# A cross attention whose softmax runs over the heads, rewritten: scores made twice on TensorE, a pipeline over three batches, and 1/sum as exp(-ln(sum)) on ScalarE

## The chip, the cores and the metric

The kernel runs on one core of a Trainium2 chip. The metric is the device time of one execution, in microseconds (us). The kernel has twelve stages, one after the other; the change touches one of them, the eleventh.

## What is computed

A stack of four layers, each with a self attention, a cross attention and a feed-forward part, every one followed by a residual add and a layer norm. The changed part is the cross attention of the last layer, called `l3x` in the kernel, with 8 batches, 256 queries and 256 keys per batch, 256 features and 16 heads of 16:

```python
energy = jnp.einsum('bhqd,bhkd->bhqk', Q, K) / scale
energy = jnp.where(mask == 0, NEG_INF, energy)
attention = jax.nn.softmax(energy, axis=1)
x = jnp.einsum('bhqk,bhkd->bhqd', attention, V)
```

The softmax is taken over axis 1, the heads. So maximum and sum over the heads are elementwise operations between sixteen 256x256 tiles, and a masked pair of query and key gives every head the share 1/16.

## The kernel before

All twelve stages keep the residual stream `x_res` in SBUF. A stage is one block of five programs, one for each engine, each in an order written out by hand, and semaphores hold them together. Scores lie transposed, keys on the partitions, so a head of a batch is a tile of 128x512 (two halves of 128 keys, 256 queries each).

In `l3_cross_stage` of before, one batch goes like this. TensorE makes 16 heads of scores (line 2720), with the sign turned over, so that the maximum is a minimum. The heads lie in slots of 32 rows with zeros, all 128 rows contract (`kt` holds zeros outside a head's own rows). ScalarE copies each head from PSUM to SBUF (2792). VectorE keeps a running minimum over pairs of heads (2852) and folds it to `low` (2855). GpSimd subtracts `low` from twelve heads (2667) and VectorE from the last four (2843). ScalarE takes exp of each (2799). VectorE sums over the heads (2852 again), folds the sum (2833), takes its reciprocal (2835), and multiplies by "not masked" (2838, `share`). In the batch after, VectorE multiplies each head by `share` (2829), and TensorE contracts with the values (2735), after a term for the masked pairs from `unif` (2729). TensorE also projects queries, keys and values (2706, 2711, 2712) for a batch that comes two later and makes the output (2752, 2753); VectorE adds the output to `x_res` (2865) and takes the statistics for the layer norm (2868).

The order of ScalarE and VectorE within a batch comes from a table of times (`copies`, `exps`, `mins`, `sums`, `probs`, `second`) that is sorted. The stages `l0x`, `l1x`, `l2a`, `l2x` and `l3a` are another function, `attention16_stage`, in which the heads lie packed and a score matmul contracts 32 rows only (lines 539 and 581), with an added table in bf16 (592).

Of the kernel before, what the change touches and what calls it, by code (L numbers as in the profile page):

```python
# [1366 lines left out]
def pack_attention(out, name, wq, wk, wv, wo, d, heads=16, kv_heads=16, bq=None, bk=None, bv=None, bo=None):  # L1367
# [47 lines left out]
def pack(i):  # L1415
# [1151 lines left out]

def l3_cross_stage(core, name, after):
# [10 lines left out]
    with ExitStack() as ctx:
# [16 lines left out]
        ps_proj = [ps(f"ps_proj{i}", [P, 2, S]) for i in range(2)]
        ps_s = [ps(f"ps_s{i}", [P, QT, S]) for i in range(2)]
        ps_o = [ps(f"ps_o{i}", [P, 2, S]) for i in range(2)]
        ps_y = ps("ps_y", [P, QT, DM])
        mask_loaded, mask_begun, mask_used = sem("mask_loaded"), sem("mask_begun"), sem("mask_used")  # L2600
        tables_ready, mask_made = sem("tables_ready"), sem("mask_made")
        xb_ready, proj_done, proj_taken = sem("xb_ready"), sem("proj_done"), sem("proj_taken")
        s_done, s_taken, low_done, exp_done = sem("s_done"), sem("s_taken"), sem("low_done"), sem("exp_done")
# [9 lines left out]
        at = (14.4, 16.2, 18, 22, 23.7, 27.5, 29.2, 33, 36.5, 38.5)
        second = [(t, *item) for t, item in zip(at, SECOND)]
        copies = [(0.9 * (h + 1), "copy", h) for h in range(HEADS)]

        own = list(range(HEADS - TAIL, HEADS))
        begun = {h: 17.5 + 0.6 * i for i, h in enumerate(own)} | {h: 18.5 + 1.2 * (h + 1) for h in range(HEADS - TAIL)}
        nth = {h: i for i, h in enumerate(own + list(range(HEADS - TAIL)))}
        subs = [(16, "sub", h) for h in own]  # L2620
        exps = [(begun[h], "exp", h) for h in range(HEADS)]
        mins = [(0.9 * (h + 1) + 0.6, "min", h) for h in range(3, HEADS, 2)]
        probs = [(14.5 + 0.5 * h, "prob", h) for h in range(HEADS)]
        sums = [(begun[h] + 0.7, "sum", h) for h in range(1, HEADS, 2) if h != own[1]] + [(40, "share", 0)]

        def turns(eng, turn):

            with eng.Fori(0, B // 2 - 1) as g:
                for par in range(2):
                    turn(g * 2 + par, par, 2)  # L2630
            for b in range(B - 2, B):
                turn(b, b % 2, B - 1 - b)
# [13 lines left out]
        def _(pool):  # L2646
            def bring(b, first=False):

                if not first:
                    pool.wait_ge(proj_taken, b * NG + 2)  # L2650
                pool.tensor_copy(xb[:, :, :], core.x[:, bass.ds(b * QT, QT), :])
                pool.tensor_copy(ct[:, :, :], core.ctx_t[:, :, bass.ds(b * S, S)])
                pool.drain().then_inc(xb_ready, 1)

            def masks(b, par):
                pool.wait_ge(mask_loaded, b * 16 + 16)
                pool.wait_ge(pv_done, (b + 1) * NQ)
                pool.sem_inc(mask_begun, 1)
                pool.tensor_scalar(unif[par][:, :, :], mask_i[:, :, :], 0.0, 1.0 / HEADS, ALU.is_equal, ALU.mult)
                pool.drain().then_inc(mask_used, 1)  # L2660
                pool.sem_inc(mask_made, 1)
# [445 lines left out]
```

## Time and profile before

| what | value |
|---|---|
| median of 3 runs (lowest to highest) | 3537.04 us (3536.06 to 3547.45) |
| the profiled execution: its time, its span | 3542.63 us, 3540.9 us |
| mean granted TensorE clock over the span | 0.89 of full speed |
| stage `l3x`, from its first instruction to its last | 2972.64 to 3442.53 us |

The profile is of one execution. The span runs from the first instruction to the last, and about 1.7 us of the execution's time lie outside it. Stages do not overlap but for the load of the next stage's weights, so a change in the length of stage `l3x` shows in full in the time. A "record" of TensorE in a row is half of an f32 matmul of the program: each f32 matmul shows as two.

### The profile page before, as it was taken

The numbers are of one execution on the slowest core, as the hardware profiler recorded it, in microseconds if no ns is written. First come the engines' busy times: TensorE is split into PE (matmuls) and PEld (weight loads), VectorE is DVE, ScalarE is ACT, GpSimd is POOL, SyncE is SP. The second block draws the span as 40 slices with busy tenths as digits, with TensorE's granted clock in tenths as the row PEclk, the third lists the DMA queues.
The fourth block names the chain that finished last, engine by engine and source line by source line (L and its number), as shares of the span: only waits on it lengthen the run. The fifth ranks groups of instructions, "written<-read, shape, count | busy, mean of one in ns | idle before, by whom it ended". The sixth has DMA issues, their size and how long they took to land. (4 is left out here: it accounts for less than half of the span.)

```text
span 3540.9 us, 60049 instructions
## 1 busy us (share of the span) xinstructions
PE 2874.7 (81%) x20602; PEld 2069.9 (58%) x20664; DVE 1954.8 (55%) x5928; ACT 1427.6 (40%) x3306; POOL 459.0 (13%) x415
## 2 busy tenths in 40 slices
PE   6998897795799988965778879827997897789875
PEld 5776564695566665643545656525775665556542
DVE  2555555103255564568876755553223564898974
ACT  5775443021266555531115435412221334555523
POOL 0000111000000001000001021130101201553430
PEclk9999998556899999997889989958999998899985
DMA  2000100131200000010010000000100000000000
GB/s 93 1 0 27 42 18 1 72 143 48 103 1 1 0 1 28 0 37 1 0 41 1 0 9 1 0 32 1 51 26 1 22 0 10 6 3 6 3 1 24
DMA packets 25813, 75.69 MB, mean 21 GB/s; under 512 B 10923, under 2 KB 12210, under 8 KB 20918
## 3 DMA queue, kind: packets, MB, share of 16 engines
q1 hardware_dynamic: 25654, 73.67, 5.7%
q8 instruction: 87, 1.43, 0.2%
q14 instruction: 72, 0.59, 0.1%
HBM read 71.57 MB, written 2.10 MB: 21 GB/s over the span
## 5 line engine op out<-in xcount | busy, mean ns | idle before, releaser
L2546 DVE SCALAR_TENSOR_TENSOR x_res<-l2f_ps_y,l2f_by_e,x_res 128x256 f32<-128x256 f32 x128 | 56.0, 479 | 235.5 <-PE l2f_ps_y L2402 235.5
L2667 POOL TENSOR_TENSOR l3x_e<-l3x_e,l3x_low 128x512 f32<-128x512 f32 x96 | 163.4, 1738 | 138.1 <-DVEq L2856 138.1
L1293 DVE CUSTOM_DVE_ANT_0 l1a_s_sb<-l1a_ps_s,causal 128x128 f32<-128x128 f32 (+1 forms) x256 | 76.0, 353 | 135.2 <-PE l1a_ps_s L1147 135.0
L2735 PE MATMUL l3x_ps_o<-l3x_e,l3x_v 128*32 128x256 f32 x512 | 101.5, 431 | 51.2 <-DVE l3x_e L2829 51.1
L2829 DVE TENSOR_TENSOR l3x_e<-l3x_e,l3x_share 128x512 f32<-128x512 f32 x128 | 140.1, 1150 | 0.8
L2852 DVE TENSOR_TENSOR arena<-l3x_e,arena 128x1024 f32<-128x1024 f32 x96 | 120.2, 1252 | 35.2 <-ACT l3x_e L2792 25.3
L2720 PE MATMUL l3x_ps_s<-l3x_qt,l3x_kt 128*128 128x256 f32 x512 | 120.6, 396 | 5.8 <-ACT l3x_v L2775 5.8
L819 DVE CUSTOM_DVE_ANT_0 l0x_masked<-l0x_pair,l0x_table 128x256 f32<-128x256 f32 x256 | 90.8, 420 | 61.4 <-PE l0x_pair L539 60.9
L819 DVE CUSTOM_DVE_ANT_0 l1x_masked<-l1x_pair,l1x_table 128x256 f32<-128x256 f32 x256 | 90.7, 420 | 59.3 <-PE l1x_pair L539 59.0
L1283 DVE TENSOR_TENSOR l0a_s_sb<-l0a_s_sb,causal 128x512 f32<-128x512 f32 x64 | 44.8, 699 | 135.8 <-ACT l0a_s_sb L1224 135.8
L1238 ACT ACTIVATE l1a_p_sb<-l1a_s_sb,l1a_row_min 128x128 f32<-128x128 f32 (+1 forms) x256 | 112.5, 443 | 0.2
L2720 PEld LDWEIGHTS l3x_ps_s<-l3x_qt,l3x_kt 128*128 128x128 f32 x512 | 89.7, 192 | 36.5 <-ACT l3x_e L2792 12.7
L2792 ACT ACTIVATE l3x_e<-l3x_ps_s 128x512 f32<-128x512 f32 x128 | 76.5, 597 | 75.4 <-PE l3x_ps_s L2720 75.4
L2735 PEld LDWEIGHTS l3x_ps_o<-l3x_e,l3x_v 128*32 128x32 f32 x512 | 39.8, 118 | 108.4 <-DVE l3x_e L2829 81.7
L2799 ACT ACTIVATE l3x_e<-l3x_e 128x512 f32<-128x512 f32 x128 | 73.2, 621 | 57.6 <-DVE l3x_e L2843 55.4
L2402 PE MATMUL l2f_ps_y<-l2f_out_part,l2f_put 128*128 128x256 bf16 x768 | 89.7, 280 | 7.3 <-POOLq L2328 4.9
L823 DVE TENSOR_REDUCE l2x_peak<-l2x_pair 128x4 f32<-128x1024 f32 x64 | 75.4, 1220 | 36.0 <-PE l2x_pair L539 34.6
L2367 PE MATMUL l2f_ps_x<-l2f_pick,l2f_x_part 128*128 128x256 bf16 x768 | 88.1, 278 | 8.0 <-DVEq L2539 8.0
L819 DVE CUSTOM_DVE_ANT_0 l3a_masked<-l3a_pair,l3a_table 128x128 f32<-128x128 f32 (+1 forms) x256 | 73.7, 353 | 30.6 <-PE l3a_pair L539 30.2
L1236 ACT ACTIVATE l0a_p_sb<-l0a_s_sb 128x128 f32<-128x128 f32 (+1 forms) x256 | 89.0, 352 | 3.3 <-DVE l0a_s_sb L1283 2.4
L2367 PEld LDWEIGHTS l2f_ps_x<-l2f_pick,l2f_x_part 128*128 128x128 bf16 x768 | 75.9, 100 | 20.6 <-issue 10.5
L2402 PEld LDWEIGHTS l2f_ps_y<-l2f_out_part,l2f_put 128*128 128x128 bf16 x768 | 75.7, 100 | 20.8 <-POOLq L2328 5.3
(728 smaller groups left out, 7263.0 us busy)
## 6 DMA issues: line engine op xcount, KB each, us to landing
l0f_w<-in_l0f_w_first SPq DMA_DIRECT2D x16, 1024.0 KB, 6.6
l0f_w<-in_l0f_w_second SPq DMA_DIRECT2D x8, 1024.0 KB, 5.7
l2f_wd<-in_l2f_wd SPq DMA_DIRECT2D x8, 768.0 KB
arena<-in_l0f_w_slot SPq DMA_DIRECT2D x2, 2048.0 KB, 7.7
arena<-in_l2f_wu SPq DMA_DIRECT2D x4, 682.0 KB
arena<-in_l2a_rpb SPq DMA_DIRECT2D x1, 2144.0 KB
l2a_rpb_t<-in_l2a_rpb_t SPq DMA_DIRECT2D x1, 2144.0 KB, 8.9
x_res<-in_x_tiles SPq DMA_DIRECT2D x1, 2048.0 KB, 7.3
```

The source lines that it names most:

```text
L819: last = dve.tensor_tensor_reduce(masked[:, 2 * half + j, cols], src[:, j, cols], tab, 1.0, -3e38, ALU.add, ALU.max, peak[t % 2][:, i, at: ...
L1236: last = act.activation(to, src, ACT.Exp, scale=a.softcap, accum_out=total)
L1238: last = act.activation(to, src, ACT.Exp, scale=-1.0, bias=row_min[:, t % RING, j, i:i + 1], accum_out=total)
L1293: last = dve.tensor_tensor_reduce(s_sb[t % 2][:, j, cols], ps_s[j][:, cols], core.causal[:, i, 0:KEYS[i]], 1.0, 3e38, ALU.add, ALU.min, ro ...
L2367: mm = pe.matmul(ps_x[:, f, :], x_part[:, i, t, f * P:(f + 1) * P], pick[j][:, t, :], start=t == 0 and i == 0, stop=t == NT - 1 and i == 2)
L2402: mm = pe.matmul(ps_y[k % 2][:, i, :], put[j][:, 2 * k + i, s, :], out_part[:, n, s, :], start=s == 0 and n == 0, stop=s == ST - 1 and n == 2)
L2667: pool.tensor_tensor(at, at, low[:, :, :], ALU.subtract).then_inc(sub_done, 1)
L2720: mm = pe.matmul(ps_s[h % 2][:, k, :], kt[:, h // PC, h % PC, k * P:(k + 1) * P], qt[:, h // PC, :], start=True, stop=True)
L2735: mm = pe.matmul(out[j * SL:(j + 1) * SL, 0, :], v[par][:, k, h, :], e[par][:, h, k, :], start=False, stop=k == QT - 1, skip_group_check=True)
L2792: act.activation(e[1 - par][:, n, :, :], ps_s[n % 2][:, :, :], ACT.Copy).then_inc(s_taken, 1)
L2829: dve.tensor_tensor(at, at, share[:, :, :], ALU.mult).then_inc(prob_done, 1)
L2852: dve.tensor_tensor(to, src[:, h - 1:h + 1, :, :], (src[:, h - 3:h - 1, :, :] if h == first else to), op)
```

## The change

The same function, rewritten after the manner of `attention16_stage`.

- The heads lie packed, eight to a chunk of 128 features. A group is four heads; four groups (t = 0 to 3) make a batch. A score matmul contracts 32 rows (`head_scores`); the four heads of a group lie on four different sets of 32 rows and write four PSUM banks.
- The scores are made twice. The first time (`"s"`) VectorE takes the maximum over the heads straight from PSUM (`raise_top`; the first half group is copied to `top` by ScalarE). `split_top` folds it and splits it into two bf16 parts. The second time (`"u"`) TensorE makes the same scores again, adds minus both parts with bf16 matmuls against minus the identity (`less_top`), and ScalarE takes exp from PSUM, two heads at a time.
- 1/sum is ScalarE's Ln, then exp of minus that, in place on `total`. The reciprocal of VectorE, the copies of the scores, and the subtractions of GpSimd and VectorE are gone.
- The loop is a pipeline of 11 turns over three batches: turn m makes the maximum of batch m, the exponentials of batch m-1 and the values of batch m-2 (its last group one turn later, with the output). The six banks of `pairs` go round as `HEAD_PAIRS` says; the ring of projections as `HEAD_RING` says: each user waits until the one before was taken.
- The packing of the weights changes on the host accordingly. Nothing outside the stage changes.

The core of the diff:

```diff
+HEAD_OPS = [(kind, t) for t in range(4) for kind in ("s", "u")]
+HEAD_PAIRS = dict(zip(HEAD_OPS, [(1, 0), (2, 1), (0, 2), (1, 0), (2, 1), (0, 2), (1, 0), (1, 2)]))
+HEAD_RING = [("xt", -1), ("v", 1), ("y", 3), ("kq0", -1), ("kq1", -1)]
...
+            def project_v(m):
+                ring_free(m, "v")
+                pe.wait_ge(v_brought, m)
...
+            def output(m):
+                ring_free(m, "y")
+                pe.wait_ge(o_taken, 2 * (m - 2))
...
+            def head_scores(kind, t, par):
+                c, h = t // 2, t % 2
+                for j in range(PC):
+                    rows = slice(j * SL, (j + 1) * SL)
+                    out = pairs[HEAD_PAIRS[kind, t][j // 2]][:, j % 2, :]
+                    for k in range(QT):
+                        mm = pe.matmul(out[:, k * S:(k + 1) * S], kz[par][rows, c, k * P:(k + 1) * P], qz[par][rows, c, h, :],
+                                       start=k == 0 or kind == "s", stop=kind == "s", skip_group_check=kind == "u")
...
+            def less_top(m, par, t):
...
+                if t == 0:
+                    pe.wait_ge(parts_ready, n + 1)
...
+                for half in range(2):
+                    banks_free(m, ("u", t), half)
+                head_scores("u", t, 1 - par)
+                for half in range(2):
                     for j in range(2):
...
+                        to = pairs[HEAD_PAIRS["u", t][half]][:, j, :]
+                        for part in (high_part, low_part):
+                            mm = pe.matmul(to, minus[:, :], part[1 - par][:, :], start=False, stop=part is low_part,
+                                           skip_group_check=True)
+                    mm.then_inc(u_done, 1)
...
+            def turn(m, par):
+                for t in range(GROUPS):
+                    less_top(m, par, t)
+                    if t == 0 and of_batch(m, -1):
+                        ring_free(m, "xt")
+                        pe.wait_ge(x_brought, m + 1)
+                        turn_x(xb)
+                    if t == 1 and of_batch(m, 3):
+                        output(m)
+                    if t >= 2 and of_batch(m, -1):
+                        project(m, t - 2)
+                    if t < 3 and of_batch(m, 0):
+                        scores(m, par, t + 1)
+                    if t == 3 and of_batch(m, -1):
+                        scores(m + 1, 1 - par, 0)
+                    values(m, par, t)
+                    if t == 0 and of_batch(m, 1):
+                        project_v(m)
...
+                    if t == 0 and of_batch(m, 2):
+                        act.wait_ge(total_ready, m - 1)
+                        act.activation(total[:, :], total[:, :], ACT.Ln)
+                        act.drain()
+                        act.activation(total[:, :], total[:, :], ACT.Exp, scale=-1.0)
+                        act.drain().then_inc(share_ready, 1)
+                    if t == 0 and of_batch(m, -1):
+                        take_x(m + 1)
...
-            def meet(items, b, par):
...
-                    if kind == "prob":
-                        at = e[par][:, h, :, :]
-                        dve.tensor_tensor(at, at, share[:, :, :], ALU.mult).then_inc(prob_done, 1)
...
-                        dve.reciprocal(share[:, :, :], share[:, :, :])
...
-                    if kind == "sub":
-                        at = e[1 - par][:, h, :, :]
-                        dve.tensor_tensor(at, at, low[:, :, :], ALU.subtract).then_inc(own_sub_done, 1)
...
+            def raise_top(t, half):
+                dve.tensor_tensor(top[:, :, :], pairs[HEAD_PAIRS["s", t][half]][:, :, :], top[:, :, :], ALU.max).then_inc(s_taken, 1)
...
+            def reduce_group(m, par, t):
...
+                dve.drain()
+                if of_batch(m, 0):
+                    dve.wait_ge(s_done, m * GROUPS + t + 1)
+                    if t > 0:
+                        raise_top(t, 0)
+                if found:
+                    n, tt, g = found
+                    ep = e[1 - par if t >= 1 else par]
+                    dve.wait_ge(exp_done, g * 2 + 2)
+                    dve.tensor_tensor(total_pair[:, :, :] if tt == 0 else total_new[:, :, :], ep[:, tt * PC:tt * PC + 2, :],
+                                      ep[:, tt * PC + 2:tt * PC + 4, :], ALU.add)
+                dve.drain()
+                if of_batch(m, 0):
+                    if t == 0:
+                        dve.wait_ge(first_taken, m + 1)
+                    raise_top(t, 1)
+                if found and tt > 0:
+                    dve.tensor_tensor(total_pair[:, :, :], total_pair[:, :, :], total_new[:, :, :], ALU.add)
+                if of_batch(m, 0) and t == 3:
+                    split_top(m, par)
+                if found and tt == 3:
+                    dve.drain()
+                    dve.tensor_tensor(total[:, :], total_pair[:, 0, :], total_pair[:, 1, :], ALU.add)
+                    dve.drain().then_inc(total_ready, 1)
...
+            def turn(m, par):
+                for t in range(GROUPS):
+                    reduce_group(m, par, t)
+                    normalise(m, par, t)
...
+                    if t == 1 and of_batch(m, 3):
+                        add(m)
```

Where instructions stand, first on VectorE in the middle of a batch of before. The rows begin at the twelve-head part of the table's order; `arena` is here the running pair of minima or sums.

```order
L2843 TENSOR_TENSOR l3x_e<-l3x_e,l3x_low 128x512 x4
L2829 TENSOR_TENSOR l3x_e<-l3x_e,l3x_share 128x512 x8
L2850 REGISTER_ALU
L2852 TENSOR_TENSOR arena<-l3x_e 128x1024
L2829 TENSOR_TENSOR l3x_e<-l3x_e,l3x_share 128x512 x3
L2852 TENSOR_TENSOR arena<-l3x_e,arena 128x1024
L2829 TENSOR_TENSOR l3x_e<-l3x_e,l3x_share 128x512
L2852 TENSOR_TENSOR arena<-l3x_e,arena 128x1024 x5
L2833 TENSOR_TENSOR l3x_share<-arena 128x512
L2835 RECIPROCAL l3x_share<-l3x_share 128x512
L2837 REGISTER_ALU
L2838 SCALAR_TENSOR_TENSOR l3x_share<-l3x_unif,l3x_share 128x512
```

VectorE now, the end of quarter t = 0 and quarter t = 1 of a turn in the loop (`l3x_total` is the sum over heads, 2958 is `raise_top`, 2972 and 2980 the sums over heads, 3011 the multiplication by `share`):

```order
L2980 TENSOR_TENSOR arena<-arena 128x1024
L2985 TENSOR_TENSOR l3x_total<-arena 128x512
L3011 TENSOR_TENSOR l3x_e<-l3x_e,l3x_share 128x1024 x2
L2965 REGISTER_ALU
L2958 TENSOR_TENSOR arena<-l3x_pair,arena 128x1024
L2971 ISA
L2972 TENSOR_TENSOR arena<-l3x_e 128x1024
L2958 TENSOR_TENSOR arena<-l3x_pair,arena 128x1024
L3007 SCALAR_TENSOR_TENSOR l3x_share<-l3x_unif,l3x_total 128x512
L3011 TENSOR_TENSOR l3x_e<-l3x_e,l3x_share 128x1024 x2
L3016 ISA
L3016 TENSOR_TENSOR x_res<-l3x_ring,x_res 128x512
```

The heads are taken two at a time, the reciprocal is gone, and a turn's add of the output (3016) stands behind quarter t = 1 in VectorE's queue, ahead of the next `raise_top`.

TensorE of before, from the projection of the values to the first score matmul of the next batch:

```order
L2712 MATMUL l3x_ps_proj<-arena,ones_row 128x256
L2711 MATMUL l3x_ps_proj<-arena,l3x_ct 128x256 x2
L2712 MATMUL l3x_ps_proj<-arena,ones_row 128x256
L2748 ISA
L2752 MATMUL l3x_ps_y<-arena,l3x_ot 128x256 x4
L2753 MATMUL l3x_ps_y<-arena,ones_row 128x256
L2752 MATMUL l3x_ps_y<-arena,l3x_ot 128x256 x4
L2753 MATMUL l3x_ps_y<-arena,ones_row 128x256
L2716 ISA
L2718 ISA
L2720 MATMUL l3x_ps_s<-l3x_qt,l3x_kt 128x256 x2
```

TensorE now, from the scores of t = 1 in quarter t = 0 to the second making of the scores in quarter t = 1 (2843 are the values, 2772 and 2773 the projection of the values, 2821 the bf16 matmuls):

```order
L2791 MATMUL l3x_pair<-l3x_qz,l3x_kz 128x256 x8
L2840 ISA
L2843 MATMUL l3x_ps_o<-l3x_e,l3x_v 32x256 x8
L2723 REGISTER_ALU
L2772 MATMUL l3x_ring<-arena,l3x_ctv 128x256 x2
L2773 MATMUL l3x_ring<-arena,ones_row 128x256
L2772 MATMUL l3x_ring<-arena,l3x_ctv 128x256 x2
L2773 MATMUL l3x_ring<-arena,ones_row 128x256
L2737 REGISTER_ALU
L2741 REGISTER_ALU
L2791 MATMUL l3x_pair<-l3x_qz,l3x_kz 128x256 x8
L2821 MATMUL l3x_pair<-l3x_high_part,l3x_minus 128x512
```

The projection of the values now stands between two groups of scores, so the second making of t = 1 is queued behind it.

ScalarE now, from the second half of the exponentials of t = 0 on (2882 is the copy of the transposed input out of the ring, 2909 the copy of an attention output, 2894 that of the values):

```order
L2918 REGISTER_ALU
L2920 ACTIVATE l3x_e<-l3x_pair 128x1024
L2939 ACT_TABLE_LOAD
L2939 ACTIVATE l3x_total<-l3x_total 128x512
L2941 ACT_TABLE_LOAD
L2941 ACTIVATE l3x_total<-l3x_total 128x512
L2881 REGISTER_ALU
L2882 ACTIVATE l3x_xt<-l3x_ring 128x512
L2906 REGISTER_ALU
L2909 ACTIVATE l3x_ot<-l3x_ps_o 128x256
L2894 ACTIVATE l3x_v_all<-l3x_ring 128x512
L2896 ACTIVATE l3x_v<-l3x_ring 128x16x16 x2
```

Two loads of function tables stand around Ln in each turn, and the copy 2882, which empties the ring for the projection of the values, is queued behind them. Before, the stage had neither Ln nor a load.

## Rows read from the trace of the kernel before

**Rows 1.** Busy time of each engine in one batch of `l3x` (windows).

```profile
core 0: us, PE busy (x) PEld busy (x) DVE busy (x) ACT busy (x) POOL busy (x), PEclk, DMA share, GB/s
3091.90:3146.04 54.14, 47.22 (x214) 30.49 (x213) 49.22 (x42) 30.03 (x59) 24.85 (x16) 0.97 0.02 5
```

**Rows 2.** Timeline of VectorE in `l3x`: start, duration, engine, line, count.

```profile
3080.58 1.23 DVE L2852 TENSOR_TENSOR arena<-l3x_e,arena 128x1024 f32<-128x1024 f32 x1
3081.72 0.68 DVE L2829 TENSOR_TENSOR l3x_e<-l3x_e,l3x_share 128x512 f32<-128x512 f32 x1
3082.49 6.42 DVE L2852 TENSOR_TENSOR arena<-l3x_e,arena 128x1024 f32<-128x1024 f32 x5
3088.99 0.94 DVE L2833 TENSOR_TENSOR l3x_share<-arena 128x512 f32<-128x512 f32 x1
3090.00 3.35 DVE L2835 RECIPROCAL l3x_share<-l3x_share 128x512 f32<-128x512 f32 x1
...
3120.33 11.34 DVE L2829 TENSOR_TENSOR l3x_e<-l3x_e,l3x_share 128x512 f32<-128x512 f32 x8
...
3420.33 9.70 DVE L2829 TENSOR_TENSOR l3x_e<-l3x_e,l3x_share 128x512 f32<-128x512 f32 x16
```

**Rows 3.** Timeline of GpSimd in `l3x`, with its longest group.

```profile
3087.75 1.64 POOL L2651 COPY l3x_xb<-x_res 128x512 f32 x1 [11.96 <-ACT l3x_v L2775]
3109.65 20.27 POOL L2667 TENSOR_TENSOR l3x_e<-l3x_e,l3x_low 128x512 f32<-128x512 f32 x12 [16.87 <-DVEq L2856]
```

**Rows 4.** Timeline of TensorE in `l3x`; the row with a colon is a window, columns as above.

```profile
3024.41 2.07 PE L2711 MATMUL l3x_ps_proj<-arena,l3x_ct 128*128 128x256 f32 x4 [6.60 <-ACT l3x_kt L2783]
3024.40:3029.50 5.10, 5.09 (x10) 2.85 (x10) 2.25 (x3) 3.28 (x6) 5.10 (x4) 0.50 0.00 0
...
3083.44 1.13 PE L2711 MATMUL l3x_ps_proj<-arena,l3x_ct 128*128 128x256 f32 x4
3091.90 14.80 PE L2720 MATMUL l3x_ps_s<-l3x_qt,l3x_kt 128*128 128x256 f32 x64
```

**Rows 5.** Timeline of TensorE in `l0x` and `l2x`, full granted clock.

```profile
452.00 0.81 PE L592 MATMUL l0x_pair<-l0x_table_t,l0x_ident_b 128*128 128x512 bf16 x3 [0.16 <-issue]
452.65 0.38 PE L605 MATMUL l0x_ps_om<-ident,l0x_peak 128*128 128x128 f32 x2
454.02 1.17 PE L539 MATMUL l0x_pair<-l0x_kz,l0x_qz 32*128 32x256 f32 x16 [0.55 <-ACT l0x_pt L758]
455.12 1.09 PE L556 MATMUL l0x_ps_om<-l0x_pt,l0x_v 128*32 128x256 f32 x16
...
2185.67 1.17 PE L539 MATMUL l2x_pair<-l2x_kz,l2x_qz 32*128 32x256 f32 x16 [1.25 <-issue]
```

**Rows 6.** ScalarE: exp of two heads, exp of one, a table load.

```profile
452.85 1.94 ACT L758 ACTIVATE l0x_pt<-l0x_pair 128x1024 f32<-128x1024 f32 x2 [0.80 <-PE l0x_pair L592]
...
L2799 ACT ACTIVATE l3x_e<-l3x_e 128x512 f32<-128x512 f32 x128 | 73.2, 621 | 57.6 <-DVE l3x_e L2843 55.4 <-POOL l3x_e L2667 1.8
...
1868.53 1.28 ACT L758 ACT_TABLE_LOAD   x1
1869.83 1.19 ACT L758 ACTIVATE l2a_pt<-l2a_biased 128x536 f32<-128x536 f32 x2
```

**Rows 7.** VectorE reading PSUM, 128x1024, in `l2x` (groups).

```profile
L823 DVE TENSOR_REDUCE l2x_peak<-l2x_pair 128x4 f32<-128x1024 f32 x64 | 75.4, 1220 | 36.0 <-PE l2x_pair L539 34.6 <-issue 1.1
```

**Rows 8.** Both ends of `l3x` (timeline).

```profile
2972.64 0.35 SPq L62 DMA_DIRECT2D arena<-in_l3f_win  x1
2977.26 1.09 PE L2701 MATMUL l3x_ps_proj<-ident,l3x_xb 128*128 128x128 f32 x4 [8.85 <-DVEq L2873]
2979.19 5.33 PE L2706 MATMUL l3x_ps_proj<-l3x_xt,arena 128*128 128x256 f32 x16 [0.84 <-ACT l3x_xt L2772]
...
3441.79 0.74 DVE L143 TENSOR_SCALAR x_res<-x_res,l3x_mv,l3x_rstd 128x256 f32<-128x256 f32 x2 [1.16 <-POOL l3x_rstd L158]
```

**Rows 9.** A drain of ScalarE behind two copies (one line's instructions).

```profile
L2439 ACTq DRAIN  x8: 1099/1101/1101, 2438.5 to 2712.3; - x8
```

More of the change, by code:

```diff
@@ L2597, in l3_cross_stage @@
[L2597 to L2603, printed above, removed]
@@ L2613, in l3_cross_stage @@
[L2613 to L2621, printed above, removed]
@@ L2622, in l3_cross_stage @@
[L2622 to L2632, printed above, removed]
+        xb, xt, ct, ctv = sb("xb", [P, QT, DM]), sb("xt", [P, FC, S]), sb("ct", [P, FC, S]), sb("ctv", [P, FC, S])
@@ new lines, in l3_cross_stage, with turns, known, of_batch @@
+        stats_ready, rstd_ready = sem("stats_ready"), sem("rstd_ready")
+        def turns(eng, turn, rounds=2):
+            for m in range(3):
+                turn(m, m % 2)
+            with eng.Fori(0, rounds) as g:
+                for j in range(2):
+                    turn(g * 2 + (3 + j), (3 + j) % 2)
+            for m in range(3 + 2 * rounds, B + 3):
+                turn(m, m % 2)
+        def known(m):
+            return isinstance(m, int)
+        def of_batch(m, back):
+            return not known(m) or 0 <= m - back < B
@@ L2646, in _ @@
         def _(pool):
[L2647 to L2661, printed above, removed]
@@ L2688, in _ @@
+            bring_x(1)
+            bring_k(1)
+            turns(pool, turn, 1)
             rstd_on_pool(core, pool, mv, rstd, stats_ready, rstd_ready, 1, NT - QT)
@@ new lines, in keys, with queries, turn_x @@
+            def keys(n, c, to):
+                src = core.ctx_t if known(n) and n == 0 else ct
+                for f in range(FC):
+                    pe.matmul(to[:, 0, :], wk[:, f, c * P:(c + 1) * P], src[:, f, 0:S], start=f == 0, stop=f == FC - 1)
+            def queries(c, to):
+                for f in range(FC):
+                    mm = pe.matmul(to[:, 1, :], wq[:, f, c * P:(c + 1) * P], xt[:, f, :], start=f == 0, stop=f == FC - 1)
+                mm.then_inc(done["kq"], 1)
+            def turn_x(rows):
+                for f in range(FC):
+                    for i in range(QT):
+                        mm = pe.transpose(ring[:, f, i * P:(i + 1) * P], rows[:, i, f * P:(f + 1) * P], core.ident[:, :])
+                mm.then_inc(done["xt"], 1)
@@ L2808, in turn, with take_x @@
-            def turn(b, par, left):
-                meet(second + (copies + exps if left else []), b, par, left)
-            act.sem_inc(proj_taken, 2)
-            act.sem_inc(s_taken, 2)
-            act.sem_inc(o_taken, 2)
-            act.sem_inc(y_done, 1)
-            act.wait_ge(tables_ready, 2)
-            for g in range(NG):
-                take(0, 0, g)
-            projections = [item for item in second if item[1] == "project"]
-            meet(copies + projections + exps, -1, 1, 2)
+            def take_x(n):
+                act.wait_ge(done["xt"], n + 1)
+                act.activation(xt[:, :, :], ring[:, :, :], ACT.Copy).then_inc(taken["xt"], 1)
@@ new lines, in take_out, with exps @@
+            def take_out(m, t):
+                found = group(m, t, 2, 2)
+                if not found:
+                    return
+                n, tt, g = found
+                c = tt // 2
+                act.wait_ge(pv_done, g + 1)
+                if c == 0:
+                    wait_past(act, done["y"], n)
+                act.activation(ot[:, c, :], ps_o[:, c, :], ACT.Copy).then_inc(o_taken, 1)
+            def exps(m, par, t):
+                found = group(m, t, 1, 0)
+                if not found:
+                    return
+                _, _, g = found
+                wait_past(act, pv_done, (m - 3) * GROUPS + t + 1)
+                for half in range(2):
+                    act.wait_ge(u_done, g * 2 + half + 1)
+                    h = t * PC + 2 * half
+                    act.activation(e[1 - par][:, h:h + 2, :], pairs[HEAD_PAIRS["u", t][half]][:, :, :], ACT.Exp).then_inc(exp_done, 1)
```

406 lines of the change are left out of this document (229 added, 177 removed).

## The prediction

> **What bounds the kernel now.** I read the windows by stage first, then, inside `l3x`, the groups by line and the timelines engine by engine. A batch takes 54.1 us, and VectorE is busy for 49.2 of them [rows 1]; TensorE is second (47 us), ScalarE and GpSimd are far behind. The reader should see in the timelines that VectorE's time is not all its own: sixteen multiplications by `share` in a row, GpSimd idle, take 9.70 us, 0.60 each; eight of them, while GpSimd subtracts `low`, take 11.34, 1.42 each [rows 2]. GpSimd does its twelve in 20.27 us, 1.69 each [rows 3], so 6.7 in that time; VectorE lost 6.5 us to them, about 1.0 each. TensorE's scores take 14.80 us for 64 records, 0.231 each [rows 4].
>
> **What goes, what comes, in one turn.** Prices on VectorE: 128x1024 from start to start 1.14 us (3080.58 to 3081.72), 1.30 with a drain behind it ((6.42 - 1.23)/4) [rows 2]; from PSUM 1.22 for one alone, as long as from SBUF [rows 6], so I take the same 1.14; 128x512 with its drain 0.8.
>
> VectorE gets 7 maxima, 4 + 3 sums and 8 multiplications of 128x1024: 22 x 1.14 = 25.1; eight drains 1.3; five pieces of 128x512 (sum folded, mask, three of `split_top`) 4.0; the output's add and statistics 1.7 as now. Sum 32.1 us against 49.2. The reciprocal (3.35 [rows 2]) and the subtractions with their toll are gone; GpSimd keeps three copies and a mask table.
>
> TensorE: a group of 16 records that contract 32 rows takes 1.10 us in `l0x` (454.02 to 455.12), because matmuls on different rows overlap; bf16 matmuls of 512 columns go at 0.217 each (three starts in 452.00 to 452.65); a group of values takes 1.09, some 1.02 without its tail [rows 5]. So per turn 8 x 1.10 = 8.8 for the scores twice, 32 x 0.217 = 7.0 for taking the maximum off, 4.1 for values, 8 records of masked terms 1.9 and 16 of projections 3.6 (at 0.231), the projection of values and the output 3.4 each (12 records at 1.13/4), transposes 0.6 [rows 4, 5]. Sum 32.8 against 47: the scores' 14.8 shrink to 4.4, and the second making with its bf16 part gives 11.4 back.
>
> ScalarE: 8 exps at 0.97, copies and projections some 8.5, Ln and exp 1.2, two table loads 2.6: 20 us. Not a bound; but where Ln stands matters.
>
> **Where the turn waits.** TensorE and VectorE are level at 32 to 33, so the period is set by how they hand over. I walk one turn from the moment VectorE ends the multiplications of t = 3 (time 0), with some 0.2 us from a last matmul to its reader and 0.1 the other way.
> - TensorE does the last values, then the second scores of t = 0 from 1.1 to 4.0 (1.10 + 8 x 0.217). ScalarE takes the exps at 3.3 and 4.3 and is free at 5.4. VectorE has the folded sum at 4.7 (sum 1.3, maximum 1.3, sum 1.3, fold 0.8) and its two multiplications at 7.0.
> - ScalarE: load 1.28, Ln 0.62, load 1.28, exp 0.62, two drains 0.2: 9.4. Then the copy of the transposed input: 10.0. Prices from [rows 7], none of which this stage had.
> - TensorE transposes (4.65), makes scores of t = 1 (5.75), values (7.1 to 8.1), and then stands: the ring is free for the projection of values only at 10.0. That runs to 13.5, the second scores of t = 1 to 16.35, the output to 19.65, scores of t = 2 to 20.75.
> - VectorE, after 7.0, does quarter t = 1 (6.9 us, the share being ready at 9.4) to 13.9 and then stands for the output until 19.9, six us, because the add is ahead of the next maximum in its queue. Add and statistics: 21.6.
> - Quarter t = 2 takes 7.2 on VectorE, to 28.8 (TensorE: second scores 22.9 to 25.75, projection 27.65, scores of t = 3 read at 28.95). Quarter t = 3 begins at 29.0 and takes 7.2, `split_top` 2.1: 38.3. TensorE waits some 1.4 us at its end.
>
> So the turn is 38.3. The Ln chain is on it: without the two loads the projection would start at 8.1, 1.9 us earlier. The reciprocal that it replaces cost VectorE 3.35, but VectorE now has six us of slack, so this exchange by itself gains little or loses.
>
> What GpSimd's copies cost VectorE the trace does not settle. Below: nothing, where they fall into the six us; one copy (3087.75 [rows 3]) ran beside the 0.94 of the fold at 3088.99 [rows 2], 0.25 more than the 0.69 usual for 128x512. Above: 1.0 as for a subtraction, four times 4.0. I take 0.25 each, from the one row of a copy: 1.0. **Turn 39.3.**
>
> A rule of the Trainium skill speaks for more. The load's row ends at 1869.81 and the exp behind it starts at 1869.83 [rows 7], so a switch costs 1.30 us. The Trainium skill (ScalarE: Activation LUTs, What ACT_TABLE_LOAD costs) gives 1283 ns and a drain of about 1380 ns, 2.66 us for each switch; by that the chain would be some 2.7 us longer and the turn 42, an estimate from that page.
>
> **The sum.** Now the stage lasts 469.9 us, 2972.6 to 3442.5 [rows 8]. After:
> - entry 10: the wait of 8.85 us for the memset of `kt` is gone; 1.1 for transposes, 5.3 for 16 records at the pace of the entry [rows 8], 1.3 of ScalarE, scores 1.1 to 2.2.
> - turn 0 (maxima only): 1.0 + 1.3, three rounds of scores 1.4 and two maxima 2.6, split 2.1: 16.5.
> - turn 1 (no multiplications, no output): second scores, projection, scores, maximum in a chain, 8.4 + 6.0 + 7.4 + 5.9 for the quarters: 27.5.
> - turn 2 (no output): 39.3 - 4.7 = 34.6. Turns 3 to 6: 157.2. Turn 7 (no transposes to wait for, no projections): 36.5.
> - turns 8 to 10 and the norm: nine quarters of 2.5 to 6 us on VectorE, 44; a Ln chain that nothing hides, 4; the last output and norm, 10.5: 58.5.
>
> Sum 340.8, 129.1 less. From the profiled execution's 3542.6 that is 3413.5; this execution was 5.6 over the median of the runs, so from the median 3407.9. I forecast 3411.
>
> **Rivals.**
> 1. VectorE never stands: the output comes early enough, and a turn falls to VectorE's 32.1 plus 1.0. Six turns save 6.3 each, 38: 3373. For it: VectorE has only 4.9 us of waits per batch now [rows 1]. Against: the order puts 3.4 + 2.9 + 3.3 us of TensorE between the ring's release and the add.
> 2. TensorE loses its clock at the waits. In `l3x`, after 6.60 us without work, four records of a projection took 2.07 us where 1.13 is usual, and the granted clock was 0.50 for the 5.1 us that followed, the lower of the two levels, 1.2 GHz [rows 4]: half of that, some 2.6 us, lost. If each of the three waits of 1.4 to 2 us did so, six turns lose 47: 3458. Against: after 1.25 us of idling 16 records took 1.17 as ever [rows 5].
> 3. GpSimd's copies cost 1.0 each: 3.0 more in each of seven turns: 3432.
> 4. ScalarE is emptied at each switch, at the 1.10 us of a drain in [rows 9]: 2.2 more on the Ln chain of seven turns: 3426. Against: no gap between load and exp [rows 7]. This is the mechanism that the drain in the Trainium skill's section named above would bring.
> 5. Slower than before: the 32-row matmuls do not overlap with this destination. Then 16 records cost 16 x 0.231 = 3.7, and eight groups 20.8 us a turn more; eight batches 166: 3577. It decides from 2.0 us more per group on (129.1 / 64), that is 3.1 for 16 records. Against: 1.17 in two stages with the same shapes [rows 5].
>
> **Chances.** Forecast, 3390 to 3435: 0.55. Rival 1: 0.13. Rival 2: 0.14. Rival 3: 0.08. Rival 4: 0.06. Rival 5: 0.04. A range from 3373 to 3450 leaves out rival 5 and most of rival 2. Under 0.3% a measurement of this kernel can hardly tell from no change; only a mixture of 2 and 5 would land there. Faster 0.95, same 0.01, slower 0.04.
>
> **What would show it.** Windows of a turn near 39 us with VectorE and TensorE busy for 32 to 35 each; VectorE standing before the add (line 3016) for the output's matmuls, some 5 us; TensorE standing before the projection of values (2772) for line 2882; 16 score records in 1.1 to 1.2 us; loads of 1.28 with nothing between them and the next activation; a granted clock over 0.9 through the loop. Wrong would be: VectorE over 38 busy in a turn (rival 3), TensorE's rows long at a low clock (2), no wait for the output (1).

## The result: 3435 us, about 104 us less, 24 us more than forecast

| | before | after |
|---|---|---|
| median (lowest to highest, 4 runs each) | 3539.4 us (3536.06 to 3547.45) | 3435.24 us (3427.07 to 3438.46) |
| profiled execution: time, span | 3542.63, 3540.9 us | 3438.46, 3436.7 us |
| stage `l3x`, first to last instruction | 469.9 us | 359.0 us (2977.31 to 3336.32) |

The ratio of the times is 0.970, 95% interval [0.967, 0.973]. In the profiled executions 110.9 us went from the stage, 4.7 came ahead of it and 2.0 behind it.

**The turns.** Windows of the changed kernel from one start of `split_top` (line 2991) to the next; columns as in [rows 1]: length, busy time and instructions of TensorE, its weight loads, VectorE, ScalarE and GpSimd, granted clock, DMA. The first row is entry and turn 0, the last the tail (turns 8 to 10 and the norm).

```profile
2977.44:3001.61 24.17, 18.11 (x104) 13.05 (x104) 9.12 (x9) 6.47 (x13) 4.41 (x11) 0.73 0.09 23
3001.61:3032.41 30.80, 24.73 (x185) 15.34 (x189) 16.22 (x15) 12.44 (x19) 3.50 (x4) 0.89 0.03 9
3032.41:3069.86 37.45, 30.72 (x226) 18.50 (x229) 24.73 (x23) 17.54 (x25) 3.77 (x4) 0.86 0.03 8
3069.86:3108.85 38.99, 33.86 (x274) 20.73 (x277) 31.52 (x30) 17.73 (x26) 5.04 (x4) 0.96 0.03 8
3108.85:3151.73 42.88, 37.01 (x274) 22.37 (x277) 31.30 (x30) 17.78 (x26) 5.03 (x4) 0.88 0.03 7
3151.73:3190.64 38.91, 33.86 (x274) 20.70 (x277) 31.31 (x30) 17.70 (x26) 5.46 (x4) 0.96 0.02 7
3190.64:3233.52 42.88, 37.02 (x274) 22.28 (x277) 30.69 (x30) 17.79 (x26) 3.68 (x3) 0.88 0.02 6
3233.52:3269.22 35.70, 30.28 (x262) 18.12 (x264) 30.91 (x30) 15.81 (x22) 3.46 (x2) 1.00 0.03 8
3269.22:3336.32 67.10, 47.48 (x319) 24.63 (x320) 50.17 (x77) 18.96 (x25) 7.03 (x5) 0.84 0.00 1
```

Read down the length and the clock together. Turns 3 to 6 run the same instructions, and VectorE's busy time is nearly the same, but they alternate: 38.9 at a mean clock of 0.96, 42.9 at 0.88. The shorter turns lose clock too, for some 3.4 us instead of 10.2. In turn 3 TensorE stood 2.38 us, and the values behind that stand (the same 16 records take 1.10 us at full clock) and the window after them show it:

```profile
3082.70 1.96 PE L2843 MATMUL l3x_ps_o<-l3x_e,l3x_v 128*32 128x256 f32 x16 [2.38 <-DVE l3x_e L3011]
3084.00:3085.00 1.00, 1.00 (x9) 0.36 (x2) 1.00 (x2) 0.85 (x2) 0.00 (x0) 0.50 0.68 178
```

**Where turn 4 loses its clock.** TensorE in turn 4, t = 0, then two windows of that stretch, then VectorE's wait in that turn (total, times, longest).

```profile
3117.94 1.17 PE L2791 MATMUL l3x_pair<-l3x_qz,l3x_kz 32*128 32x256 f32 x16
3121.43 1.10 PE L2843 MATMUL l3x_ps_o<-l3x_e,l3x_v 128*32 128x256 f32 x16 [2.32 <-DVE l3x_e L3011]
3123.43 1.81 PE L2772 MATMUL l3x_ring<-arena,l3x_ctv 128*128 128x256 f32 x4 [0.90 <-ACT l3x_xt L2882]
3126.32 2.08 PE L2772 MATMUL l3x_ring<-arena,l3x_ctv 128*128 128x256 f32 x4
3129.34 2.10 PE L2791 MATMUL l3x_pair<-l3x_qz,l3x_kz 32*128 32x256 f32 x16
```

```profile
3119.00:3122.60 3.60, 1.20 (x20) 0.49 (x16) 3.44 (x3) 3.52 (x4) 2.60 (x1) 1.00 0.00 0
...
3126.00:3130.00 4.00, 4.00 (x15) 2.67 (x18) 2.22 (x2) 0.42 (x1) 0.39 (x1) 0.50 0.00 0
```

```profile
DVE x_res L3016 <- PE l3x_ring L2782: 9.6, 1, 9.6
```

Sixteen score records take 1.17 us before the stand and 2.10 behind it: TensorE stood 2.3 us for VectorE's multiplications and 0.9 for the copy behind the Ln chain, and ran at 0.50, 1.2 GHz, until 3134. VectorE then waits 9.6 us for the output, 5.5 in turn 3. In turn 6 it was stands of 1.70 and 1.52 us, for the same two causes, ahead of the same loss.

**The Ln chain** on ScalarE in that turn:

```profile
3118.70 1.28 ACT L2939 ACT_TABLE_LOAD   x1
3120.00 0.63 ACT L2939 ACTIVATE l3x_total<-l3x_total 128x512 f32<-128x512 f32 x1
3120.68 1.28 ACT L2941 ACT_TABLE_LOAD   x1
3121.98 0.63 ACT L2941 ACTIVATE l3x_total<-l3x_total 128x512 f32<-128x512 f32 x1
3122.78 0.60 ACT L2882 ACTIVATE l3x_xt<-l3x_ring 128x512 f32<-128x512 f32 x1 [0.17 <-issue]
```

It takes 4.1 us from the first load to the copy, as walked in the forecast, with no gap between load and activation.

### The profile page after: what moved, and what is told of

It is laid out like the page before. It is cut to its first block and busy times, and to the rows that moved or that the text cites. A ratio compares the mean times of both kernels' runs of the same rounds, so it can differ in the third digit from the quotient of the medians.

```text
span 3436.7 us, 60320 instructions
## 1 busy us (share of the span) xinstructions
PE 2788.8 (81%) x21084; PEld 2000.1 (58%) x21176; DVE 1815.3 (53%) x5841; ACT 1329.4 (39%) x3034; POOL 297.9 (9%) x328
## 3 DMA queue, kind: packets, MB, share of 16 engines
q8 instruction: 93, 1.52, 0.2%
## 5 line engine op out<-in xcount | busy, mean ns | idle before, releaser
L2920 ACT ACTIVATE l3x_e<-l3x_pair 128x1024 f32<-128x1024 f32 x64 | 62.5, 1021 | 118.9 <-PE l3x_pair L2821 118.9
L2791 PE MATMUL l3x_pair<-l3x_qz,l3x_kz 32*128 32x256 f32 x1024 | 81.1, 427 | 15.8 <-DVE arena L2958 7.1
L2958 DVE TENSOR_TENSOR arena<-l3x_pair,arena 128x1024 f32<-128x1024 f32 x56 | 68.6, 1225 | 45.4 <-PE l3x_pair L2791 32.1
L758 ACT ACTIVATE l0x_pt<-l0x_pair 128x1024 f32<-128x1024 f32 x64 | 62.0, 1021 | 60.8 <-PE l0x_pair L592 60.8
L758 ACT ACTIVATE l1x_pt<-l1x_pair 128x1024 f32<-128x1024 f32 x64 | 62.0, 1021 | 55.2 <-PE l1x_pair L592 54.2
L1115 PE MATMUL l0a_ring<-l0a_xt,arena 128*128 128x256 f32 x320 | 79.5, 395 | 4.1 <-ACT l0a_xt L1205 4.1
L2111 PE MATMUL l1f_ps_y<-l1f_wt_dn,l1f_ht 128*128 128x256 f32 x192 | 66.0, 501 | 17.0 <-ACT l1f_ht L2143 17.0
L3011 DVE TENSOR_TENSOR l3x_e<-l3x_e,l3x_share 128x1024 f32<-128x1024 f32 x64 | 78.4, 1266 | 2.6
L1625 PE MATMUL l0f_bank<-l0f_slots,l0f_w 128*128 x384 | 76.0, 378 | 3.5 <-ACT l0f_slots L1794 1.6
```

The source lines that it names most:

```text
L758: act.activation(pt[tt % 2][:, 2 * half:2 * half + 2, :], src[:, :, 0:a.t_width], ACT.Exp).then_inc(exp_done, 1)
L1115: mm = pe.matmul(out[:, j, :], weight[:, f, (c + j) * P:(c + j + 1) * P], xt[:, f, :], start=f == 0, stop=f == FC - 1)
L1625: mm = pe.matmul(ps_h[c % 2][:, 0:w], w1[j][:, f, c * P:(c + 1) * P], src(f, e), start=f == 0, stop=f == FC - 1)
L2791: mm = pe.matmul(out[:, k * S:(k + 1) * S], kz[par][rows, c, k * P:(k + 1) * P], qz[par][rows, c, h, :], start=k == 0 or kind == "s", stop ...
L3011: dve.tensor_tensor(p, p, share[at][:, :].unsqueeze(1).to_broadcast([P, 2, WIDE]), ALU.mult).then_inc(prob_done, 1)
```

## The experiments

The edits are against the changed kernel where nothing else is said. Medians are of five runs (twelve in one case), ratios to runs of the kernel before on the same chip. A difference of medians holds a few us from outside the stage as well: in the profiles of runs 1 to 4 and 7 to 9, which are edits of the changed kernel, stage `l3x` lasts 339.0, 323.4, 346.0, 372.2, 322.0, 318.3 and 314.4 us, against 359.0.

### 1. The copy ahead of the Ln chain

```diff
 exps(m, par, t)
+if t == 0 and of_batch(m, -1):
+    take_x(m + 1)
 if t == 0 and of_batch(m, 2):
...
-if t == 0 and of_batch(m, -1):
-    take_x(m + 1)
```

> Edit against the changed kernel: at t = 0 ScalarE copies the transposed input (line 2882) ahead of the Ln chain instead of behind it. Theory A (TensorE's stand at t = 0 costs twice, once as waiting and once as a low granted clock afterwards): the wait of 0.9 us before the projection of values in turns 4 and 6 and of 4.3 us in turn 2 goes, these turns look like turns 3 and 5 (38.9 us, granted clock 0.96), the wait of 2.3 us for the multiplications stays: about 10 us less than the changed kernel, near 3425. Rival B (turns 4 and 6 are long for another cause, such as the end of the loop, and the low clock only goes with it): 1 us less in each of two turns, 4 in turn 2, at most 6 us less, and turns 4 and 6 still near 42 us.

Measured 3412.1 us, 0.9645 [0.9632, 0.9658]; 23 less (20 in the stage), more than either theory said. Turns 3 and 5 by window, the same TensorE row in each, and TensorE's stand in turn 2 of the changed kernel:

```profile
3055.08:3092.41 37.33, 32.84 (x278) 20.02 (x277) 31.92 (x30) 17.62 (x26) 5.54 (x4) 1.00 0.03 8
...
3129.48:3172.79 43.31, 39.09 (x278) 22.82 (x277) 31.32 (x30) 17.78 (x26) 5.10 (x4) 0.84 0.02 6
```

```profile
3067.92 1.10 PE L2843 MATMUL l3x_ps_o<-l3x_e,l3x_v 128*32 128x256 f32 x16 [2.38 <-DVE l3x_e L3011]
...
3142.13 1.96 PE L2843 MATMUL l3x_ps_o<-l3x_e,l3x_v 128*32 128x256 f32 x16 [2.39 <-DVE l3x_e L3011]
```

```profile
3044.87 1.76 PE L2772 MATMUL l3x_ring<-arena,l3x_ctv 128*128 128x256 f32 x4 [4.26 <-ACT l3x_xt L2882]
```

Turn 2 fell from 37.45 to 28.90 us, since TensorE no longer stood 4.3 us there; turns 3, 4 and 6 took 36.4 to 37.3. But turn 5 took 43.3. The same stand, 2.38 and 2.39 us, cost nothing once and 6 us once: a stand of that length is a risk, not a price.

### 2. The projection of values ahead of the last values too

```diff
-values(m, par, t)
 if t == 0 and of_batch(m, 1):
     project_v(m)
+values(m, par, t)
```

> Edit: the copy ahead of the Ln chain as in the run before, and TensorE's projection of values (line 2772) ahead of the last quarter of values (2843) at t = 0. Theory A: TensorE stands under 0.5 us at t = 0, the granted clock stays at 1.00 through a turn, the output comes 3 us earlier, VectorE stands 3 us before the add instead of 5.5 to 10: turns of 36 us, about 25 us less than the changed kernel, near 3410. Rival B: the wait moves behind the projection or into the next quarter, turns of 39 and 42 us as before, at most 6 us less. If VectorE then never stands before the add, it is the bound: 33 us per turn and about 3395.

Measured 3396.6 us, 0.9594 [0.9581, 0.9607], 39 less than the changed kernel. One turn (all of 3 to 6 are alike), and VectorE's wait in it:

```profile
3093.97:3128.93 34.96, 33.01 (x278) 19.90 (x277) 31.30 (x30) 17.58 (x26) 6.05 (x4) 1.00 0.03 9
```

```profile
DVE x_res L3016 <- PE l3x_ring L2782: 1.7, 1, 1.7
```

The stand at t = 0 is gone and the clock stays at 1.00; TensorE is busy for 33.0 of 35.0 us. In the stage 35.6 us are gone. The turn is 1 us shorter than expected: TensorE is nearly the bound. The median lies near the 3395 of the third case, but that case did not come about: VectorE still stands 1.7 us before the add.

### 3. More work in the stand

```diff
+again = 2 if t == 1 and (not known(m) or m >= 3) else 0
+for _ in range(again):
+    head_scores("s", t, par)
 head_scores("s", t, par).then_inc(s_done, 1)
```

> Edit: from turn 3 on, TensorE makes the scores of t = 1 three times into the same banks before it signals them; 32 records, 2.2 us more work in each of turns 3 to 7, put into the 2.3 us in which it stood for VectorE. No wait is taken away. Theory A: the stand no longer costs clock; turns 4 and 6 fall from 42.9 to about 39 us and turns 3 and 5 stay at 39 or lose 1 us: 5 to 10 us less than the changed kernel in spite of the added work. Rival B: the added work is hidden or costs up to 2 us per turn: 0 to 10 us more.

Measured 3419.2 us, 0.9670 [0.9656, 0.9684], 16 less with more work. Turns 1, 3 and 4:

```profile
2995.47:3023.47 28.00, 22.55 (x188) 14.04 (x189) 16.13 (x15) 12.24 (x19) 3.40 (x4) 1.00 0.03 10
3061.93:3100.18 38.25, 34.83 (x310) 21.89 (x309) 31.93 (x30) 17.62 (x26) 4.62 (x4) 1.00 0.03 8
3100.18:3138.22 38.04, 34.90 (x310) 21.95 (x309) 31.72 (x30) 17.66 (x26) 5.04 (x4) 1.00 0.03 8
```

The count of TensorE's records says 310, 32 more than the 278 that the same turn shows in run 1 (the 274 of the changed kernel's trace lacks a few), and the alternation is gone. Turns 3 to 6 fell by 11.3 us; the rest of the 16 lies outside the edit (turn 1 took 28.0 at a clock of 1.00 instead of 30.8, turn 2 was 1.0 longer, the stage began 5.6 us earlier). Since the edit only adds work and takes no wait away, this shows that the low clock, not the wait, made turns 4 and 6 long. Rival B of experiments 1 and 3 falls.

### 4. VectorE's reciprocal back

```diff
 dve.tensor_tensor(total[:, :], total_pair[:, 0, :], total_pair[:, 1, :], ALU.add)
-dve.drain().then_inc(total_ready, 1)
+dve.drain()
+dve.reciprocal(total[:, :], total[:, :])
+dve.drain().then_inc(share_ready, 1)
```

and ScalarE's Ln chain is left out.

> Edit: the reciprocal of the sum over heads is made by VectorE's reciprocal behind the fold (3.35 us on 128x512 in the kernel before), no Ln, no exp of minus ln, no table load in this stage; all else as in the changed kernel. As the forecast had it (the exchange gains little or loses, since the Ln chain is on the path and VectorE has slack): within 5 us of the changed kernel. Rival (the reciprocal stands ahead of VectorE's multiplications of t = 0, for which TensorE waits): TensorE's wait before line 2843 grows from 2.3 to 5.7 us, the projection of values starts 1.5 us later, and the clock falls in every turn: 10 to 30 us more than the changed kernel.

Measured 3445.4 us, 0.9751 [0.9732, 0.9770], 10 more than the changed kernel; the intervals of the two do not touch. The row of VectorE, and TensorE's wait in turn 4:

```profile
3098.94 3.35 DVE L2981 RECIPROCAL l3x_total<-l3x_total 128x512 f32<-128x512 f32 x1
```

```profile
PE l3x_ps_o L2843 <- DVE l3x_e L3007: 6.5, 2, 5.1
```

TensorE stands 5.1 us for the multiplications that the reciprocal delays (2.3 before); turns 3 to 7 take 212.1 us against 199.4, and the tail 78.8 against 67.1; turn 2, whose t = 0 has no multiplications, gains 7.9 back. (Turn 1 was 2.8 shorter too, but it has no chain, and run 3 shows the same 28.0.) The clock fell in each of turns 3 to 7, to a mean of 0.85 to 0.96. So against a reciprocal in this place the exchange is worth about 10 us by the medians, 13 by the stage. A reciprocal behind the multiplications of t = 0, where VectorE could take it out of its wait for the output, was not run.

### 5. The exchange alone, in the kernel before

```diff
 dve.tensor_tensor(share[:, :, :], sum_pair[:, 0], sum_pair[:, 1], ALU.add)
-dve.drain()
-dve.reciprocal(share[:, :, :], share[:, :, :])
-dve.drain()
+dve.drain().then_inc(total_ready, 1)
+dve.wait_ge(share_ready, b + 2)
```

with Ln and exp of minus ln on ScalarE between the two semaphores.

> Edit to the kernel before, one part of the change alone: the reciprocal of the sum over heads as ScalarE's exp of minus ln, the attention as it was. Theory A (it pays only where the chain runs beside work that does not need it): VectorE, whose next instruction is the mask with the share, waits 4.1 us for the chain where the reciprocal took 3.35: 0 to 10 us more than the kernel before. Rival B (VectorE is the bound, so what is taken from it is gained): 3.35 us in each of 8 batches, 27 us less.

Measured 3552.65 us, 1.0018 [1.0008, 1.0027] of before: 3 to 10 us slower, where rival B expected 27 less. VectorE's rows around the gap:

```profile
3098.47 0.94 DVE L2840 TENSOR_TENSOR l3x_share<-arena 128x512 f32<-128x512 f32 x1
3102.14 0.69 DVE L2844 SCALAR_TENSOR_TENSOR l3x_share<-l3x_unif,l3x_share 128x512 f32<-128x512 f32 x1 [2.73 <-ACTq L2806]
...
3152.63 0.94 DVE L2840 TENSOR_TENSOR l3x_share<-arena 128x512 f32<-128x512 f32 x1
```

From fold to mask it is 3.67 us instead of 4.52, since the first load runs ahead of the sum; but ScalarE's copies of the next scores come later, VectorE waits 1.28 us for the first two of them instead of 0.43, and the batch in the loop is 54.16 us, as before. So the exchange gains nothing there, and rival B falls. Of the 6.8 us by which this profile's stage is longer, 4.9 lie at the entry, ahead of the first exchange: the values' projection there, four records in 1.13 us in the kernel before, took 2.07. That is the clock again (0.69 instead of 1.00 over those 15 us), so how much of the small loss is the exchange's stays open. In these two kernels the exchange gained 10 us where other work stands beside the chain and nothing where none does.

### 6. The kernel before without GpSimd's subtractions

```diff
-pool.tensor_tensor(at, at, low[:, :, :], ALU.subtract).then_inc(sub_done, 1)
+pool.sem_inc(sub_done, 1)
```

> Edit to the kernel before: GpSimd leaves out its twelve subtractions of the minimum per batch, which leaves them out of the result. Theory A (each of them took about 1.0 us from VectorE, as the forecast had it): VectorE's eight multiplications take 5 us instead of 11.3, the batch 47 to 49 us instead of 54.1, 40 to 55 us less in all. Rival B (the multiplications beside them are slow for another cause): 11 us as before and at most 10 us less.

Measured 3473.5 us, 0.9803 [0.9790, 0.9815]: 72 less, for a kernel that leaves the subtraction from twelve heads out of its result. VectorE's multiplications and own subtractions, which [rows 2] show at 11.34 for the eight, and one repeated row of two batches:

```profile
3096.03 0.69 DVE L2828 TENSOR_TENSOR l3x_e<-l3x_e,l3x_share 128x512 f32<-128x512 f32 x1
...
3100.81 2.49 DVE L2842 TENSOR_TENSOR l3x_e<-l3x_e,l3x_low 128x512 f32<-128x512 f32 x4
3103.22 4.90 DVE L2828 TENSOR_TENSOR l3x_e<-l3x_e,l3x_share 128x512 f32<-128x512 f32 x8
...
3141.04 0.68 DVE L2828 TENSOR_TENSOR l3x_e<-l3x_e,l3x_share 128x512 f32<-128x512 f32 x1
```

Eight take 4.90 instead of 11.34, four subtractions 2.49 instead of 6.78, three more multiplications 1.90 instead of 4.05: the toll was 12.9 us per batch, twice the 6.5 of the forecast, which had counted the eight alone. The batch is 43.6 or 45.0 us, by turns, instead of 54.1; not all of the 12.9 came through, as VectorE's waits for ScalarE's copies grew from 3.6 to 6.4 us in the longer one. The Trainium skill (SBUF — State Buffer, Who interferes with whom) says that a VectorE instruction with two SBUF inputs contends with a GpSimd instruction that reads SBUF; these rows agree, 11.34 beside it against 4.90 alone.

### 7 to 9. The tail

Run 7 adds to run 2 four groups of scores that nobody reads, in the last turn but one, where TensorE stood 5.1 us. Run 8 adds three moves. Run 9 adds two more groups of scores ahead of the last values. The third move of run 8, GpSimd's mask table behind its copy for the values, is left out below, and so are the lines that take `values` and `aggregate` away from their old places.

```diff
 less_top(m, par, t)
+if known(m) and m == B and t == 0:          # run 8, moved from turn 7, t = 3
+    values(m - 1, 1 - par, 3)
+if known(m) and m == B + 1 and t == 0:      # run 7
+    pe.wait_ge(exp_done, 2 * B * GROUPS)
+    for _ in range(4):
+        head_scores("s", 0, par)
+if known(m) and m == B + 2 and t == 0:      # run 9
+    for _ in range(2):
+        head_scores("s", 0, par)
...
-if t == 1 and of_batch(m, 3):               # VectorE, run 8
+if t == (3 if known(m) and m == B + 1 else 1) and of_batch(m, 3):
     add(m)
```

> Edit against the kernel with both copies and projection moved (expected there: see that run): in the last turn but one, TensorE makes four groups of scores that nobody reads (4.4 us) in the 5 us in which it stands for the Ln chain and the first multiplications. Theory A (the low granted clock of 0.50 over the 16 us that follow is the price of that stand): the clock stays at 1.00 there, the output's 12 records take 3.9 us instead of 6.4, VectorE's wait before that add falls from 5.6 to about 3 us: 2.5 to 4 us less in the tail, 67.1 to about 64. Rival B: the tail stays at 67 or grows.

> Edit: the two moves and the filling as in the run before, and three more: GpSimd makes the mask table behind its copy for the values (beside VectorE's wait instead of beside its multiplications), the last values of turn 7 go behind the second scores of turn 8, VectorE's last add but one goes behind the multiplications. Theory A: turns near 34.5 us or the same 35.0 (VectorE's two multiplications at t = 0 fall from 2.97 to 2.4 us, but TensorE waits for the add and not for them), the tail 8 to 10 us shorter than 67: near 3386. Rival B: TensorE and VectorE stand elsewhere in the tail instead, 3393 to 3397.

> Edit to the kernel with all moves and the filling in the last turn but one: two more groups of scores that nobody reads, 2.2 us, in TensorE's last stand of 2.75 us, ahead of the last quarter of values. Theory A (every stand of over 2 us that is left in the tail can cost the clock of what follows): the last output's 12 records take 3.9 us at a granted clock of 1.00 instead of 6.3 at 0.50, VectorE's wait before the last add falls from 4.35 to about 1.5 us, the tail from 62 to about 59.3, the median 2 to 3 us lower. Rival B (the clock falls there for another cause, such as too little work in the whole tail): the last output stays at 6.3 us and the tail at 62.

Run 7: 3397.8 us, 0.9586 [0.9574, 0.9599], no gain over run 2. Rows of VectorE's two last adds, and of TensorE's last values and last output:

```profile
3271.18 0.69 DVE L3020 TENSOR_TENSOR x_res<-l3x_ring,x_res 128x512 f32<-128x512 f32 x1 [1.85 <-PE l3x_ring L2782]
...
3290.37 0.69 DVE L3020 TENSOR_TENSOR x_res<-l3x_ring,x_res 128x512 f32<-128x512 f32 x1 [5.78 <-PE l3x_ring L2782]
```

```profile
3281.41 1.96 PE L2843 MATMUL l3x_ps_o<-l3x_e,l3x_v 128*32 128x256 f32 x16 [1.41 <-DVE l3x_e L3015]
...
3283.99 2.04 PE L2781 MATMUL l3x_ring<-arena,l3x_ot 128*128 128x256 f32 x4 [0.62 <-ACT l3x_ot L2913]
```

The first add waits 1.85 us instead of 5.64 (about 3 was expected). But the clock now fell 17 us further into the tail, behind stands of 2.03, 0.85 and 1.41 us, and the last add waits 5.78 instead of 1.99: what was gained was given back, and the tail is 67.1 us as before. Theory A had the mechanism and not the outcome.

Run 8: 3394.9 us, 0.9571 [0.9555, 0.9587]; tail 61.95 us, turns 34.96. The tail gave 5.2 us of the 8 to 10 that were expected, and the median lies where rival B had it. With the mask table made later, VectorE's busy time in a turn fell from 31.3 to 30.9 us, and no turn changed. The last output still ran at 0.50. Run 9: 3387.0 us, 0.9561 [0.9540, 0.9582], stage 314.4 us. Its tail, and its last add:

```profile
3227.88:3287.34 59.46, 47.82 (x418) 27.92 (x420) 50.44 (x77) 19.06 (x25) 6.85 (x5) 0.95 0.00 1
```

```profile
3283.24 0.69 DVE L3026 TENSOR_TENSOR x_res<-l3x_ring,x_res 128x512 f32<-128x512 f32 x1 [0.55 <-PE l3x_ring L2782]
```

The last add waits 0.55 us, and the tail fell by the 2.5 us expected. The intervals of runs 8 and 9 overlap, so the gain of run 9 over run 8 rests on these rows. Run 9 has the lowest median, 48 us under the changed kernel, and the shortest stage, by 44.7 us.

## Why the prediction was right, and where it was not

The measured 3435.24 us lies at the upper edge of the forecast's band of 3390 to 3435 and inside its wider range. The direction was right, and so was the balance of the engines: a turn on VectorE costs 31.3 us (forecast 32.1, and 1.0 for copies), on TensorE 33.0 at a granted clock of 1.00 (run 2; forecast 32.8), and VectorE stands for the output. That turns 3 and 5 took 38.9 where 39.3 was forecast is partly luck: 3.4 us of them ran at the lower clock, which the forecast had at nothing. Sixteen score records of 32 rows take 1.17 us, so rival 5 falls. Rival 1 was not there in the changed kernel (VectorE waits 5.5 to 9.6 us), but run 2 comes to within 2 us of it. Rival 4 falls: load to next activation takes 1.30 us. The Trainium skill (ScalarE: Activation LUTs, What ACT_TABLE_LOAD costs) gives 2.66 with the drain; the load of 1283 ns agrees with these rows, the drain does not show, and the measurement decides. The Trainium skill (ScalarE: Activation LUTs, Table sets: the hidden batching unit) says that ln followed by exp needs one load, as one set holds both; here a load stands ahead of each, in all eight turns that have a chain, and the measurement decides again. Rival 3 is small: a copy of GpSimd beside two multiplications of VectorE made them 2.56 instead of 2.36 us, copy and mask table together 2.97, and moving the mask table away changed no turn (run 8).

In the profiled execution the miss is 25.0 us (3438.5 against 3413.5):

| term | forecast | measured | off |
|---|---|---|---|
| entry and turn 0, with the split | 26.5 | 26.4 | -0.1 |
| turn 1 | 27.5 | 30.8 | +3.3 |
| turn 2 | 34.6 | 37.45 | +2.9 |
| turns 3 to 6 | 157.2 | 163.7 | +6.5 |
| turn 7 | 36.5 | 35.7 | -0.8 |
| turns 8 to 10 and norm | 58.5 | 65.0 | +6.5 |
| other stages | as before | 4.7 and 2.0 more | +6.7 |

Two slips of the forecast hardly matter: the four quarters of turn 1 add up to 27.7, not 27.5, and its pointers to [rows 6] and [rows 7] are exchanged.

- The step that failed is the dismissal of rival 2, "after 1.25 us of idling 16 records took 1.17 as ever". It was taken from one stand, half as long as the 2.3 us here, and its own sign for the rival, TensorE's rows long at a low clock, came. With the clock at 1.00 the changed kernel's own order gives turns of 38.0 (run 3), under the 39.3 forecast. So rival 2 happened: TensorE ran at 0.50 for 10.2 us in each of turns 2, 4 and 6 and for 3.4 in turns 3 and 5, and turns 4 and 6 came out 3.6 us over the forecast. Turn 1, whose code run 3 leaves as it is, took 28.0 there at a clock of 1.00.
- The walk of the turn put TensorE's longer stand behind the last values, at the Ln chain (1.9 us, against 1.4 ahead of them). Most of it lies ahead of them, 1.7 to 2.4 us for VectorE's multiplications; the chain adds 0 to 1.5. Only in turn 2, which has no multiplications at t = 0 yet, does the chain show in full: 4.3 us of standing, and 8.5 with what followed (run 1).
- "This exchange by itself gains little or loses" is wrong against the reciprocal of run 4, right behind the fold: the exchange gains about 10 us, because that reciprocal stands ahead of the multiplications for which TensorE waits. It holds of the kernel before (run 5), and for a reciprocal in VectorE's wait for the output it stays open.
- The tail's 6.5 us are only partly settled. Filling TensorE's stands in it and reordering it brought its window from 67.1 to 59.5 (the forecast's 58.5 is 60.6 there, with the split); a filling alone moved the loss to a later place and gained nothing.
- The 4.7 us ahead of the stage are not the change's: in the eight profiles of the changed kernel and its variants, which share all code ahead of the stage, it began between 2966.3 and 2977.3 us.

What stays open is which stand costs the clock. In run 1 two equal ones, 2.38 and 2.39 us, ended differently, and the rows read here do not tell them apart beforehand; in turn 6 and in run 7 two or three shorter ones in a row went ahead of a fall.

## What to carry to other kernels

When two engines are level and hand work to each other, walk the order for stands of TensorE, of some 2 us or several shorter ones close together, and move independent work into them: the order of two lines (runs 1 and 2) took 36 us from the stage, a third of the 111 that the whole rewrite had taken. Moving an operation to another engine paid here where something else ran beside it and where what its old engine did next was waited for, and not otherwise. Count what one engine loses to another on every instruction that runs beside the other, not on the longest group alone (12.9 us per batch against 6.5, run 6).

## What was not expected of the hardware

Added work on TensorE made the kernel faster: 32 more records per turn took 11.3 us from four turns, as the granted clock stayed at 1.00 instead of falling to 0.50. And at 1.2 GHz the loss is not confined to the stand: in turn 4, after 2.3 and 0.9 us of standing, TensorE ran at half for 10.2 us.
